# A decoder layer on eight cores: the last wait before each instruction is carried by the instruction itself

## The diff under test

The engine handed to each of four programs (TensorE, ScalarE, GpSimd, VectorE) is wrapped. A wait is held back until the next wait or the next instruction: at the next wait the held one is emitted as a single instruction, at the next instruction it is attached to that instruction. No wait is added, dropped or put behind another instruction. SyncE, which issues the transfers, keeps its single waits.

```diff
+class Carrying:
+    def __init__(self, engine):
+        self.engine, self.last, self.room = engine, None, None
+
+    def wait_ge(self, semaphore, value):
+        if self.last is not None:
+            self.engine.wait_ge(*self.last)
+        self.last = (semaphore, value)
+
+    def carry(self, instruction):
+        if self.last is not None:
+            instruction._wait_ge(*self.last)
+        self.last = self.room = None
+        return instruction
+
+    def matmul(self, *args, **kwargs):
+        return self.carry(self.engine.matmul(*args, **kwargs))
...
         @block.tensor
-        def _(pe):
+        def _(engine):
+            pe = Carrying(engine)
...
         @block.scalar
-        def _(act):
+        def _(engine):
+            act = Carrying(engine)
...
         @block.gpsimd
-        def _(pool):
+        def _(engine):
+            pool = Carrying(engine)
...
         @block.vector
-        def _(dve):
+        def _(engine):
+            dve = Carrying(engine)
```

More of the change, by code:

```diff
@@ L79, with transpose, activation, bn_aggr @@
 ).split()
+class Carrying:
[12 more added lines that the diff above has]
+        return self.carry(self.engine.matmul(*args, **kwargs))
+    def transpose(self, *args, **kwargs):
+        return self.carry(self.engine.transpose(*args, **kwargs))
+    def activation(self, *args, **kwargs):
+        return self.carry(self.engine.activation(*args, **kwargs))
+    def bn_aggr(self, *args, **kwargs):
+        return self.carry(self.engine.bn_aggr(*args, **kwargs))
+    def bn_stats(self, *args, **kwargs):
+        return self.carry(self.engine.bn_stats(*args, **kwargs))
+    def reciprocal(self, *args, **kwargs):
+        return self.carry(self.engine.reciprocal(*args, **kwargs))
+    def scalar_tensor_tensor(self, *args, **kwargs):
+        return self.carry(self.engine.scalar_tensor_tensor(*args, **kwargs))
+    def tensor_copy(self, *args, **kwargs):
+        return self.carry(self.engine.tensor_copy(*args, **kwargs))
+    def tensor_reduce(self, *args, **kwargs):
+        return self.carry(self.engine.tensor_reduce(*args, **kwargs))
+    def tensor_scalar(self, *args, **kwargs):
+        return self.carry(self.engine.tensor_scalar(*args, **kwargs))
+    def tensor_tensor(self, *args, **kwargs):
+        return self.carry(self.engine.tensor_tensor(*args, **kwargs))
+    def memset(self, *args, **kwargs):
+        return self.carry(self.engine.memset(*args, **kwargs))
 def build(nc, xt, x, ctxt, w_self, w_cross, w_ffn, small, out):
```

## The program it belongs to

```python
def reference(x, ctx_1024, ...):
    x = _layernorm(x + _L0_attn_ref(x, Wq, bq, Wk, bk, Wv, bv, Wo, bo, et_gate, is_gate, time_bias), axis=-1)
    x = _layernorm(x + _L0_xattn_ref(x, ctx_1024, Wq, Wkv, Wout, bout), axis=-1)
    x = _layernorm(x + _L0_ffn_ref(x, w_gate, w_up, w_down), axis=-1)
    return x

# attention, 16 heads of 16:
    attn = softmax(q @ k.T / sqrt(16) + bias);  out = (attn @ v) @ Wo.T + bo
# feed-forward, width 704:
    def fp4_linear(x, w):
        return jnp.einsum('bsk,nk->bsn', fp4_quant_dequant(x), fp4_quant_dequant(w))
    h = jax.nn.silu(fp4_linear(x, w_gate)) * fp4_linear(x, w_up)
    return fp4_linear(h, w_down)
# fp4_quant_dequant: per block of 16, scale = max|x| / 6, round to {0, .5, 1, 1.5, 2, 3, 4, 6}
```

## Where the time went without the edit

| what | value |
|---|---|
| time, median of 3 | 475.44 us (475.0 to 475.56) |
| the profiled execution: time; span of its slowest core | 475.68 us; 474.1 us |
| instructions in the span | 17071 |
| busy: TensorE, VectorE, ScalarE, GpSimd | 86%, 76%, 62%, 30% of the span |
| granted TensorE clock, mean of the slowest core | 0.970 |

### Profiler output for the unedited kernel

One profiled execution on the slowest core, in us unless ns is written; L12 is line 12 of the kernel. 1 busy time (PEld: TensorE's weight loads), 2 busy tenths in 40 slices (PEclk: granted clock), 3 DMA queues, 4 the chain that ended last, 5 costly groups with the idle time before them and its releaser, 6 DMA issues.

```text
span 474.1 us, 17071 instructions; the slowest of 8 cores (468.7 to 474.1 us)
## 1 busy us (share of the span) xinstructions
PE 406.8 (86%) x5856; PEld 297.6 (63%) x5856; DVE 360.7 (76%) x965; ACT 296.2 (62%) x597; POOL 142.7 (30%) x259
## 2 busy tenths in 40 slices
PE   6579898898899967797999999999999999886993
PEld 6447566565677855565667766776677666654451
DVE  4479898889974332568999998989999989897380
ACT  3468778688796556446666766676667666652122
POOL 2022322323311331112255325532543254224301
PEclk9899999999999998799999999999999999999796
DMA  7941141231222110000010011001100100000000
GB/s 163 321 150 22 14 68 15 60 54 27 30 53 25 35 40 9 24 22 3 24 37 16 22 36 35 20 20 35 35 17 22 36 13 12 4 12 12 1 11 24
DMA packets 42615, 18.72 MB, mean 39 GB/s; under 512 B 34082, under 2 KB 40482, under 8 KB 42404
## 3 DMA queue, kind: packets, MB, share of 16 engines
q1 hardware_dynamic: 42532, 17.64, 15.2%
HBM read 13.44 MB, written 4.19 MB: 37 GB/s over the span
## 4 chain that ended last, share of the span: by engine, by line
PE 45%; DVE 27%; issue 14%; ACT 8%; DMA 2%; DVEq 1%; POOL 1%; SPq 1%; ACTq 0%; POOLq 0%
DVE mx L1042 10%; PE scores L502 9%; PE work L301 6%; PE work L354 3%; ACT e L655 3%; PE work L517 3%; PE scores L330 3%; PE scores L373 3%; PE work L360 2%; PE work L492 2%; DMA wself<-w_self 2%; PE work L307 2%; PE work L291 2%; PE work L405 2%; DVE q L1018 2%
## 5 line engine op out<-in xcount | busy, mean ns | idle before, releaser
L1042 DVE TENSOR_REDUCE mx<-scores 128x8 bf16<-128x1024 f32 x64 | 76.4, 1218 | 2.6 <-PE scores L320 2.2
L502 PE MATMUL scores<-wgu,xqt 128*128 128x352 f16 x384 | 67.2, 313 | 0.0
L655 ACT ACTIVATE e<-scores 128x1024 f32<-128x1024 f32 x64 | 62.4, 1034 | 6.2 <-PE scores L337 5.9
L934 POOL TENSOR_TENSOR var_f<-mv_f,eps 128x1 f32<-128x1 f32 x16 | 6.7, 418 | 131.7 <-DVE mv_f L1140 131.7
L502 PEld LDWEIGHTS scores<-wgu,xqt 128*128 128x128 f16 x384 | 35.8, 98 | 15.9
L681 ACT ACTIVATE scores<-bias_kq 128x1024 f32<-128x1024 f32 x32 | 32.8, 1025 | 14.2 <-DVE mx L1042 14.1
L354 PE MATMUL work<-e,v 128*32 128x128 f32 x1024 | 36.7, 284 | 1.5 <-ACT e L655 0.8
L517 PE MATMUL work<-wdn,hqt 128*128 128x256 f16 x288 | 37.4, 277 | 0.0
L780 ACT ACTIVATE q<-work,qk_scale 128x256 f16<-128x256 f32 x64 | 28.5, 471 | 13.6 <-PE work L492 8.1
L768 ACT ACTIVATE hqt<-work 128x384 f16<-128x384 f32 x64 | 27.9, 487 | 12.7 <-PE work L523 9.5
L901 POOL TENSOR_TENSOR wnorm<-wnorm,wmagic 128x384 f32<-128x384 f32 x12 | 11.9, 996 | 69.4 <-DVE wnorm L1113 69.4
(11 more groups left out here) (166 smaller groups left out, 1016.9 us busy)
## 6 DMA issues: line engine op xcount, KB each, us to landing
wraw<-w_ffn SPq DMA_DIRECT2D x3, 768.0 KB, 14.8
x_o<-x SPq DMA_DIRECT2D x16, 128.0 KB, 2.2
ctx_dram<-ctx SPq DMA_DIRECT2D x16, 128.0 KB, 3.3
wraw<-ctxt SPq DMA_DIRECT2D x4, 512.0 KB, 5.5
att<-ctx_dram SPq DMA_DIRECT2D x16, 128.0 KB, 2.2
out<-y_sb SPq DMA_DIRECT2D x16, 128.0 KB, 1.7
xt_a<-xt SPq DMA_DIRECT2D x3, 512.0 KB, 16.3
wcross<-w_cross SPq DMA_DIRECT2D x1, 1024.0 KB, 18.4
```

Source lines behind the costliest of these rows:

```text
L502: ins = pe.matmul(scores[:, 2 * half + kind, 0:HALF], xqt16[:, x_part, c, :], wgu[:, w_part, c, at:at + HALF], start=(n + c == 0), stop=(x ...
L655: act.activation(t.e[:, 2 * pair:2 * pair + 2, :, :].rearrange("p g h n -> p (g h n)"), scores[:, 2 * pair:2 * pair + 2, :].rearrange("p g ...
L1042: dve.tensor_reduce(at[:, 2 * pair:2 * pair + 2, :, 0], scores[:, 2 * pair:2 * pair + 2, :].rearrange("p g (h k) -> p g h k", k=P), AX_X, ...
```

## Timing with the edit

New time over old: 0.9406, so faster.

The changed kernel takes 446.86 us (median of 4, 446.19 to 447.63) against 475.22 us before, measured beside it: a ratio of 0.9406, 95% interval 0.9384 to 0.9429, or 28.4 us less. The prediction was 466.7 us, range 457 to 474.5. The direction was right, and the gain was more than three times as large.

The account below looks back on a forecast made before the run. TensorE and VectorE together were taken to bound the kernel. About 290 handoffs times 0.03 us gave 8.7 us; 475.4 minus 8.7 made 466.7 us, range 457 to 474.5.

Parts of the forecast that it names:

- What bounds the kernel: Cross-attention and feed-forward stretch: TensorE busy 154.85 us of 166.00, VectorE 151.22; the change acts between their pieces of work.
- The count of handoffs: Chain of waits: about ten late-ending waits per step of 16.1 us, about 290 over the 474.1 us span.
- The size of a handoff: Gap after a late-ending wait: only decoding and handing over can move ahead of the signal, 0.03 us each.
- A satisfied wait costs nothing, and carrying it brings nothing: Waits long satisfied: no visible cost, read from VectorE's L1136 starting while the instruction before it still ran; no gain.
- My own example of a late wait: VectorE's L1054 began 0.17 us after the reciprocal it needs, taken as a gap left by a late-ending wait.
- about 1,500 instructions fewer: Dispatch on the engines: about 1,500 fewer instructions, off the path as long as the queues are full.
- A saving on one side alone can be absorbed: TensorE's work is unchanged, so a TensorE piece beside it can absorb a saving on VectorE or ScalarE alone.
- The way to the other side: TensorE's weight loads take up carried waits, holding back loads: 0.05 us per handoff, about 6 us net, 481 us; slower 0.07.

## Review

### Why the direction was right and the size was not

**The main cause.** The kernel took 446.9 us instead of 475.2, 28.4 us less, mainly because an instruction that holds its wait itself starts 60 to 71 ns sooner after the signal than one behind a single wait. An instruction that waits with its engine idle (a late start) now starts 23 ns after the counter's update on VectorE and ScalarE, 42 on TensorE and 68 on GpSimd, where it was 94, 83, 104 and 134 ns. It is shown for VectorE, ScalarE and GpSimd by two kernels that ran the same 16,469 instructions, with TensorE's waits carried in both. With the other three engines' waits as single instructions in front of what needs them, the time was 469.0 us. With those waits carried, and repeated as single instructions behind, it was 448.9 us. TensorE is the smaller part: with only its waits carried the kernel took 6.0 us less. How much of this is the earlier start and how much the single waits themselves, which cost this engine something even when satisfied, was not separated.

**What bounds the kernel: held.** I said that TensorE and VectorE bound it, and that the change acts on the gaps between their pieces of work. Busy times changed by 2.9 us on TensorE and 4.6 us on VectorE, the part of the chain shown as issue, in which no engine's work is, from 66 to 40 us.

**The count of handoffs: near.** A handoff is a late start on the chain that ended last. I read about ten in one step of 16 us of the second loop and took 290 over the span. The step is 15.7 us, from maxima to maxima. Following the signals back gives 292 to 316 on one core of the kernel before. But I had read them mostly as one engine waiting for another: about 140 are VectorE waiting for its own last result.

**The size of a handoff: this step failed.** I estimated that 0.03 us of each could move ahead of the signal, "about a quarter of the gap shown as issue". It was 0.060 to 0.071 us, 60 to 76% of the time from signal to start on VectorE, ScalarE and TensorE; the matmul behind the load started 0.089 us sooner. I had put most of the gap down to the travel of the signal. The travel can't be more than what is left when the wait is carried, 23 ns on VectorE. Of VectorE's 94 ns the single wait itself took 21 and the way from its end to the instruction 45, and both fell away; I had allowed only for a part of the second. With 0.066 for 0.03 us the sum of the prediction would have been 290 x 0.066 = 19.1 us and 456 us. The other 9 us are not in this term; the steps below have candidates.

The Trainium skill, page "Perfetto Trace Analysis", section "Per-instruction lifecycle: what the profiler-reported window actually captures", describes the difference: an instruction of VectorE or ScalarE is decoded and pushed into a wait queue before it waits, while a sequencer-only instruction waits in the sequencer, which fetches the next one only after it. The trace agrees, with 23 ns for the first kind and 94 and 83 ns for the second.

**A satisfied wait costs nothing, and carrying it brings nothing: this failed too.** I drew it from one VectorE instruction that had started while the one before it still ran, and there it holds: with 1,639 satisfied single waits put behind instructions of VectorE, ScalarE and GpSimd the time rose by 2.6 us. It fails in two places. Between a wait that ends late and the instruction, a satisfied single wait costs 69 ns on VectorE, 55 on ScalarE and 111 on TensorE (163 against 94 ns, 138 against 83, 215 against 104). My own example of a late wait, VectorE's product 0.17 us behind its reciprocal, is such a case: only the satisfied wait of its two is carried now, and the gap is 0.10 us. And on TensorE, 602 satisfied waits put behind the weight loads cost 6.7 us. Right behind a load that was waited for, the next one came 43 ns later on average, and 57 to 69 ns where the two otherwise start 3, 4 or 15 ns apart; behind a load whose signal was older it came 1.2 ns later. I also counted about 1,500 instructions fewer; it was 2,241.

**A saving on one side alone can be absorbed: held, and it works both ways.** With only VectorE's waits carried the kernel took 11.8 us less; VectorE's on top of the three others' gave 18.3 us. I used the thought only to hold the forecast down. Here both sides of the path were shortened at once, and the whole was more than the sum of the sides.

**The way to the other side did not occur.** I feared that a weight load that takes up the wait would hold back loads that today run ahead. The load does take up the wait, and starts 42 ns after the signal instead of 104.

**How far the parts make up the 28.4 us.** The late starts on the path took 31.7 to 33.1 us together before and 12.6 to 14.2 us after, by two ways of counting, so 17.5 to 20.5 us less. They are counted at the weight load; the further 27 ns of the matmul at some 55 of them are 1.5 us. On TensorE the steps over waits that were long satisfied became 4.6 us shorter per core, all of it counted as if on the path. TensorE's busy time fell by 2.9 us for the same matmuls. These make 26.5 to 29.5 us, but the last two are upper bounds and the parts can overlap, so the sum is no proof.

**The clock.** The granted clock, as a mean over all cores, was 0.973 in seven runs of the kernel before and 0.986 in four of the changed one. Within one kernel a core with a clock lower by 0.01 had a span longer by 2.2 us before and 2.9 us after, as a trend over its runs. By these numbers I estimate that 3 to 4 us of the 28.4 came with the higher clock; no run isolates it, and it can overlap with the parts above.

That VectorE's waits for its own results carry more of the gain than its waits for others rests on the count along the path and wasn't tried alone.

### What to carry to other kernels

Let each instruction hold its last wait itself, on every engine at once: it took 60 to 71 ns off a late start behind one wait here, also where an engine waits for its own last result. (On GpSimd, with the last signal on the first of two waits, it took nothing off: 134 and 161 ns.) Where several waits stand in a row, put the one that ends last into the instruction. An instruction whose last signal came at the single wait in front still started after 94, 83 and 104 ns (VectorE, ScalarE, TensorE), and after 24, 23 and 42 ns where it came at the carried one. The changed kernel has some 120 starts of the first kind on each core; another order of the waits was not tried. To size such a change, count the late starts along the chain, own results included, and take the time from the start of the single wait's record to the start of the instruction (66 ns on VectorE and 62 on ScalarE, where 71 and 60 came off); don't guess how much of the gap is travel. Check in the timeline that the engine really stood idle: the chain shows "issue" in front of a VectorE product here that in truth followed VectorE's own maxima without idle time.

### What the runs showed of the hardware

- From the update of a counter to the start of an instruction that carries the wait it takes 23 ns on VectorE and ScalarE, 42 ns to a weight load of TensorE (46 to its matmul), 68 ns on GpSimd. The spread is small: for VectorE the 10th and 90th percentiles are 23 and 24 ns.
- A satisfied single wait behind an instruction is nearly free on VectorE, ScalarE and GpSimd (1,639 for 2.6 us) but not on TensorE (602 for 6.7 us). Between a wait that ends late and its instruction it costs 69 ns on VectorE, 55 on ScalarE and 111 on TensorE.
- The gains of the two sides of this pipeline together are more than their sum: 11.8 us for VectorE alone and 9.9 us for all but VectorE, 28.4 us together.
